# A four-layer attention and expert kernel: projections and a bias as fp16 halves, the last output norm and the first input norms on VectorE, and a re-laid step order

## The chip, the cores and the metric

One core of a Trainium2 chip runs the whole program. The metric is device microseconds of one execution, the median of several runs. The engines are TensorE (PE; its weight loads are listed as PEld), VectorE (DVE), ScalarE (ACT), GpSimd (POOL) and SyncE (SP), which issues the transfers. Each engine works through its own instruction list in order, and semaphores tie the lists together.

## The reference

Sixteen samples x of 128 tokens by 128 channels pass through four residual layers; each layer normalises its input first. `ctx_1024` holds 77 context tokens per sample. Cut to what matters:

```python
x = x + softmax(norm(x) @ ctx.T) @ ctx                       # layer A
x = x + moe_attention(norm(x))                               # layer B: 2 of 4 experts mix Wq, Wk, Wv; 16 heads; Wo
x = x + rope_cross_attention(norm(x), ctx, Wq, Wk, Wv, Wo)   # layer C: 16 heads of 8 channels
# layer D, with x its input after the norm
attn = causal_attention(x, Wq, Wk, Wv)                       # 16 heads
y = x + layernorm(attn, ln1_g, ln1_b)
combine = softmax over the top 2 of y @ gate_W, scattered to 8 experts
h = relu(einsum('nd,edf->enf', y, W1) + b1)                  # 8 experts, 512 wide
eo = einsum('enf,efd->end', h, W2) + b2
out = y + layernorm(einsum('ne,end->nd', combine, eo), ln2_g, ln2_b)
# and the layer's own residual: the result is x + out
```

## The kernel before, in words

The sixteen samples form eight jobs of two samples each (`SPS` 2, `JOBS` 8). Five lanes (`LANES`) each hold the buffers of one job; jobs 0 to 4 run in the lanes' first round (g = 0), jobs 5 to 7 in lanes 0 to 2 again. A sixth strand, `MOE`, runs the experts of the jobs one after the other, and a seventh, `PRE`, prepares the expert weights once.

A lane's way (`way`) is a fixed list of steps: norms (`ln1`, `ln2`), hops of the kind "TensorE into a PSUM bank, then another engine reads it" (`A.xT`, `C.q`, `D.qk`, `D.v`, `D.cT` ...), stackings of the heads (`stack`), score passes with a maximum (`M`), exponentials (`E`), weighted sums (`PV`) and the choice of experts (`top`). The string `ORDER` (836 digits) says which strand takes its next step, and `TAKEN` which of the eight PSUM banks each step uses. Every engine walks the same list of steps in the same order and does its own part of each, so `ORDER` sets the order on all engines at once.

What the change touches:
- A norm: VectorE computes mean and variance (`ln1`, L1021, L1024); GpSimd adds epsilon (L1159), subtracts the mean (L1160), takes the power -1/2 (L1163) and multiplies (`ln2`, L1167).
- C.xT and D.xT: TensorE transposes the normed x into PSUM (L539), ScalarE copies it to the f32 tile xnT (L801). C.q and D.qk: two f32 products of 256 columns with weights out of `pk` (L576, L577). D.v: two f32 products of 128 columns (L580). The profile counts each f32 product as two instructions.
- The choice in D: VectorE brings the logits to SBUF (D.lg), GpSimd ranks them, VectorE makes the weights `comb` (`weigh`, L921 to L944) while GpSimd makes the low half of y, `ylo` (L1206), at the same step. D.cT transposes comb (L608), VectorE copies it to combT (L1008).
- An expert strand: `moe_start` multiplies combT by the second bias in f32 (L734); 16 steps `moe` each compute two units of the first layer as three fp16 products of halves (L743 to L745) and, two steps later, the second layer (L681 in f32, L690 and L694 from halves). ScalarE applies bias and relu (L884); VectorE rounds every other unit (L1098) and GpSimd makes its low half (L1203; VectorE, L1101, in the last job). VectorE sums experts into acc (L1014).
- The output norm (`moe_end`, `moe_out`): VectorE moments, GpSimd four small operations (L1127 to L1130), ScalarE normalises acc into zF (L825), GpSimd multiplies by g2 and adds base (L1214, L1216), SyncE stores.
- At A.pT of the first round GpSimd clears and sets the value tile of the lane (L1171, L1173). ScalarE and VectorE split W1 into halves (`split`, L851, L1088).

## Time and profile before

| | us |
|---|---|
| median of 3 runs | 480.44 (479.44 to 483.3) |
| the profiled execution | 480.46 |
| its span, first to last instruction | 478.7 |
| busy: PE / DVE / ACT / POOL | 444.1 / 347.1 / 338.6 / 264.2 |
| mean granted TensorE clock, share of full | 0.967 |

Times in the rows count from the span's start. A timeline row gives start, length, engine, source line, operation and tiles (buffer numbers left out); in brackets stands how long the engine had been idle and what ended that. A row of stretches gives the stretch, its length, then the busy time and the instruction count of PE, PEld, DVE, ACT and POOL, the granted TensorE clock, the share of the DMA engines and GB/s. Matmuls are pipelined: a row's length includes the way through the array, so what one costs in a stream is the distance from its start to the next start.

### The profile page before, as it was taken

How to read it: one execution, taken by the hardware profiler on the slowest of the kernel's cores; microseconds unless marked ns; L12 is line 12 of the kernel's file. 1: busy time of each engine (PE TensorE's matmuls, PEld its weight loads, DVE VectorE, ACT ScalarE, POOL GpSimd, SP SyncE). 2: the span in 40 equal slices, each digit the busy share in tenths (PEclk: the TensorE clock that was granted, in tenths of full speed). 3: DMA queues.
4: the chain of work that ended last, by engine and by line, in shares of the span. 5: the costliest groups of instructions: out<-in, count | busy, mean ns of one | idle time of the engine just before them, and what ended most of it. 6: DMA issues, size and time to landing. Idle time of an engine off the chain costs nothing.

```text
span 478.7 us, 18876 instructions
## 1 busy us (share of the span) xinstructions
PE 444.1 (93%) x7733; PEld 369.8 (77%) x7733; DVE 347.1 (73%) x1041; ACT 338.6 (71%) x830; POOL 264.2 (55%) x512
## 2 busy tenths in 40 slices
PE   6879988988989999999999999999999999999893
PEld 4646565766666988788888888898898889889793
DVE  2688997887878688698975697757826948456563
ACT  2467777868967876976779868877687585665452
POOL 6794352141238586568474367484455766677302
PEclk9778998989999999999999999999999999999898
DMA  6930000000000000000000000000000000000000
GB/s 188 395 135 2 9 3 9 9 4 3 3 3 14 3 14 3 14 3 3 12 3 15 3 3 1 14 3 2 3 14 3 3 14 3 1 13 2 12 1 12
DMA packets 7948, 11.45 MB, mean 24 GB/s; under 512 B 600, under 2 KB 7224, under 8 KB 7480
## 3 DMA queue, kind: packets, MB, share of 16 engines
q1 hardware_dynamic: 7864, 10.24, 6.4%
q8 instruction: 63, 1.03, 0.9%
q14 instruction: 21, 0.17, 0.1%
HBM read 9.19 MB, written 1.05 MB: 21 GB/s over the span
## 4 chain that ended last, share of the span: by engine, by line
PE 69%; DVE 15%; POOL 4%; ACT 4%; issue 4%; SPq 1%; DMA 1%; POOLq 0%; DVEq 0%; ACTq 0%
PE bk L681 10%; PE bk L670 8%; PE bk L743 5%; PE bk L690 5%; PE bk L745 5%; PE bk L744 5%; DVE m L1083 4%; PE bk L656 4%; PE bk L694 3%; PE bk L649 3%; PE bk L626 2%; ACT w1f L863 2%; PE bk L530 2%; PE bk L590 2%; PE bk L576 2%
## 5 line engine op out<-in xcount | busy, mean ns | idle before, releaser
L884 ACT ACTIVATE hT<-bk,pk 128x256 f32<-128x256 f32 x256 | 107.2, 481 | 38.0 <-PE bk L745 37.2
L863 ACT ACTIVATE w1f<-bk 128x512 f32<-128x512 f32 (+1 forms) x192 | 98.7, 603 | 25.0 <-PE bk L656 24.4
L1203 POOL TENSOR_TENSOR w2f<-hT,w2f 128x256 f16<-128x256 f32 x112 | 75.6, 680 | 65.8 <-DVE w2f L1098 65.8
L1083 DVE TENSOR_REDUCE m<-bk 128x4 f16<-128x512 f32 (+1 forms) x192 | 105.5, 616 | 8.6 <-PE bk L656 8.3
L681 PE MATMUL bk<-w2f,hT 128*128 128x128 f32 x512 | 79.7, 278 | 0.0
L1098 DVE CAST w2f<-hT 128x256 f16<-128x256 f32 x128 | 45.9, 361 | 40.9 <-ACT hT L884 39.9
L743 PE MATMUL bk<-yhi,w1hi 128*128 128x256 f16 x256 | 70.6, 276 | 0.3 <-DVE acc L1014 0.2
L745 PE MATMUL bk<-yhi,w1lo 128*128 128x256 f16 x256 | 70.3, 274 | 0.0
L744 PE MATMUL bk<-ylo,w1hi 128*128 128x256 f16 x256 | 70.2, 274 | 0.0
L681 PEld LDWEIGHTS bk<-w2f,hT 128*128 128x128 f32 x512 | 67.6, 192 | 2.0 <-ACT hT L884 0.3
L670 PE MATMUL bk<-w1f,val 128*32 128x128 f32 (+1 forms) x1536 | 53.1, 281 | 1.2 <-ACT w1f L863 1.1
L656 PE MATMUL bk<-qk 32*128 32x128 f16 (+2 forms) x1536 | 46.1, 215 | 4.5 <-ACT w1f L863 1.9
L670 PEld LDWEIGHTS bk<-w1f,val 128*32 128x32 f32 (+1 forms) x1536 | 40.8, 112 | 9.3 <-issue 4.2
L1014 DVE SCALAR_TENSOR_TENSOR acc<-bk,comb,acc 128x128 f32<-128x128 f32 x128 | 38.4, 341 | 6.5 <-PE bk L694 6.4
L656 PEld LDWEIGHTS bk<-qk 32*128 32x128 f16 (+1 forms) x1536 | 32.8, 98 | 12.6 <-issue 9.0
L690 PE MATMUL bk<-w2hi,w2f 128*128 128x128 f16 x256 | 42.5, 220 | 0.0
L846 ACT ACTIVATE qk<-bk 128x512 f16<-128x512 f32 x72 | 37.8, 601 | 6.6 <-PE bk L626 6.4
L1159 POOL TENSOR_SCALAR ve<-mv 128x2 f32<-128x2 f32 x40 | 9.5, 237 | 54.6 <-DVE mv L1024 54.5
L694 PE MATMUL bk<-w2hi,w2f 128*128 128x128 f16 x256 | 35.3, 219 | 0.4 <-POOL w2f L1203 0.2
L690 PE MATMUL bk<-w2f 128*128 128x128 f16 x192 | 31.7, 219 | 0.0
L743 PEld LDWEIGHTS bk<-yhi,w1hi 128*128 128x128 f16 x256 | 25.7, 100 | 7.8 <-issue 2.9
L1163 POOL TENSOR_TENSOR rstd<-ve,neghalf 128x2 f32<-128x2 f32 x40 | 29.0, 726 | 0.0
(162 smaller groups left out, 971.6 us busy)
## 6 DMA issues: line engine op xcount, KB each, us to landing
w1f<-in_w SPq DMA_DIRECT2D x1, 2048.0 KB, 14.1
w2f<-in_w SPq DMA_DIRECT2D x1, 2048.0 KB, 17.1
pk<-in_pack SPq DMA_DIRECT2D x1, 1690.0 KB, 7.6
xin<-in_x SPq DMA_DIRECT2D x8, 128.0 KB, 2.3
out<-outb SPq DMA_DIRECT2D x8, 128.0 KB, 1.8
ctxT<-in_turned SPq DMA_DIRECT2D x8, 77.0 KB
cin<-in_ctx SPq DMA_DIRECT2D x8, 77.0 KB
hf<-in_half SPq DMA_DIRECT2D x1, 416.0 KB, 9.7
```

What stands on the lines that cost most here:

```text
L656: last = mm(o, qs if q_first else ks, ks if q_first else qs, start=q_first and L != "D", stop=L != "D" or t == NT - 1)
L670: last = mm(o[32 * t:32 * t + 32, (2 * i + a) * T:(2 * i + a + 1) * T], val[s][0:nk, m, SHIFT * r:SHIFT * r + 32], probs[0:nk, ring(n, q), ...
L681: last = mm(o[:, i * D:(i + 1) * D], hT[:, k % HRING, i * T:(i + 1) * T], w2f[:, k, :], start=c == 0 and i == 0, stop=False, skip_group_ch ...
L690: mm(o[:, i * D:(i + 1) * D], hi[:, i * T:(i + 1) * T], w, start=False, stop=False, skip_group_check=True)
L694: last = mm(o[:, i * D:(i + 1) * D], lo[:, i * T:(i + 1) * T], w2hi[:, k // 2, :], start=False, stop=c == CH - 1, skip_group_check=True)
L743: mm(o[:, m * W:(m + 1) * W], hi, yhi[s][:], start=True, stop=False)
L744: mm(o[:, m * W:(m + 1) * W], hi, ylo[s][:], start=False, stop=False)
L745: last = mm(o[:, m * W:(m + 1) * W], lo, yhi[s][:], start=False, stop=True)
L863: act.activation(probs[0:nk, ring(n, q), :], bank(g, st, q)[0:nk, :], ACT.Exp, scale=SCALE[L]).then_inc(s_exp, 1)
L884: act.activation(hT[:, k % HRING, :], bank(g, st)[:, m * W:(m + 1) * W], ACT.Relu, bias=P("b1")[:, k:k + 1]).then_inc(s_relu, 1)
L1083: dve.tensor_reduce(m8[s][:, i, NT * q:NT * (q + 1), 0], bank(g, st, q)[:, 0:NT * nk].rearrange("p (t k) -> p t k", t=NT), X_AXIS, ALU.max ...
L1203: pool.tensor_tensor(hlo(u), hT[:, k % HRING, :], hhi(u), ALU.subtract).then_inc(s_hlo, 1)
```

## The change

- **Projections as halves.** C.q, D.qk and D.v become three fp16 products each in place of one in f32: high by high, weight high by x low, weight low by x high. ScalarE writes the high half of x at C.xT and D.xT straight into the tile of xnT seen as fp16, and VectorE, which did nothing at these steps, subtracts it from PSUM for the low half. Two new `PRE` steps `proj` split the weights once (ScalarE rounds, VectorE subtracts in place).
- **Second bias as halves.** GpSimd writes three parts of comb (high, high, low) into `halved`, one fp16 transpose of 96 columns turns them (D.cT), and one fp16 product with `b2s` (high, low, high of the bias on 96 partitions) replaces the f32 one. A new `PRE` step `bias` makes b2s; the load of the bias grows from 16 to 96 partitions.
- **Last output norm.** Only for the last job: VectorE subtracts the mean and multiplies by g2, then multiplies by rstdF and adds base; GpSimd makes rstdF alone, ScalarE nothing. zF shares its memory with outb, so the other jobs' norm on ScalarE waits for the store before.
- **First norms.** For norm A of the first round (`by_dve`) VectorE subtracts and scales in one operation per sample; GpSimd adds epsilon and takes the power.
- **The memset** of the value tile moves on GpSimd from A.pT to B.hid.
- **ORDER and TAKEN** are new (839 digits: three more steps).

```diff
-    "0004110001404022141010011234234202466610610123066200130140642362401200134233110024102042103020100232"
+    "0120410021403104201401240213406301342310223666064101066402100206616041210042313100421020214002201300"
...
+HALVES = ((0, 0), (0, 1), (1, 0))
...
-        return [("split", lane, n) for n in range(SPLITS)] + [("part", lane, n) for n in range(PARTED)]
+        return [("proj", lane, n) for n in range(2)] + [("split", lane, n) for n in range(SPLITS)] + [("part", lane, n) for n in range(PARTED)] + [("bias", lane)]
...
+        b2s = sb("b2s", [96, SPS * D], F16)
...
+        xparts = [t[:].bitcast(F16).rearrange("p (h w) -> p h w", h=2) for t in xnT]
+        whi = sb("whi", [128, 5 * D], F16)
...
-        combT = per_lane(sb, "combT", [SPS * E1, T])
+        halved = per_lane(sb, "halved", [128, 3, 32], F16)
+        combT = per_lane(sb, "combT", [96, T], F16)
...
-        zF = sb("zF", [128, SPS, D])
         outb = sb("outb", [128, SPS, D])
+        zF = outb
...
+        def by_dve(g, N):
+
+            return N == "A" and g == 0
...
-                    a, b = ("wq", "wqp") if h == "C.q" else ("dq", "dk")
-                    mm(o[:, 0:W], P(a), xnT[s][:], start=True, stop=True)
-                    last = mm(o[:, W:2 * W], P(b), xnT[s][:], start=True, stop=True)
+                    if g == 0:
+                        pe.wait_ge(s_wparts, 2 if h == "C.q" else 4)
+                    for n in range(2):
+                        a = n if h == "C.q" else 2 + n
+                        for k, (wh, xh) in enumerate(HALVES):
+                            last = mm(o[:, n * W:(n + 1) * W], wparts(wh, a), xparts[s][:, xh, :],
+                                      start=k == 0, stop=k == 2)
                 elif h == "D.v":
                     for i in range(SPS):
-                        last = mm(o[:, i * D:(i + 1) * D], xnT[s][:, i * T:(i + 1) * T], P("dv"),
-                                  start=True, stop=True)
+                        for k, (wh, xh) in enumerate(HALVES):
+                            last = mm(o[:, i * D:(i + 1) * D], xparts[s][:, xh, i * T:(i + 1) * T],
+                                      wparts(wh, 4), start=k == 0, stop=k == 2)
...
                 elif h == "D.cT":
-                    pe.wait_ge(s_comb[s], g + 1)
-                    last = pe.transpose(o[0:SPS * E1, 0:T], comb[s][:].rearrange("p i e -> p (i e)"), ident)
+                    pe.wait_ge(s_y16[s], 2 * g + 1)
+                    last = pe.transpose(o[:].bitcast(F16)[0:96, 0:T],
+                                        halved[s][:].rearrange("p n e -> p (n e)"), ident16)
...
-                    last = mm(o[:, 0:SPS * D], combT[s][:], b2f[:], start=True, stop=True)
+                    last = mm(o[:, 0:SPS * D], combT[s][:], b2s[:], start=True, stop=True)
...
+                elif h in ("C.xT", "D.xT"):
+                    act.activation(xparts[s][:, 0, :], o[:, 0:W], ACT.Copy).then_inc(s_hi[s], 1)
+                    return
...
+                elif kind == "proj":
+                    src, hi, lo = proj_of(st[2])
+                    act.wait_ge(s_const, N_CONST * 16)
+                    after(act, s_wparts, 2 * st[2])
+                    act.activation(hi, src, ACT.Copy).then_inc(s_wparts, 1)
...
+                elif kind == "bias":
+                    act.wait_ge(s_moe, N_MOE * 16)
+                    act.activation(b2s[:], b2f[:], ACT.Copy).then_inc(s_b2, 1)
...
+                elif h in ("C.xT", "D.xT"):
+                    dve.wait_ge(s_hi[s], turn(ROUNDED, g, h))
+                    dve.tensor_tensor(xparts[s][:, 1, :], o[:, 0:W], xparts[s][:, 0, :], ALU.subtract
+                                      ).then_inc(s_read[s], 1)
...
+                elif kind == "ln2" and by_dve(g, st[2]):
+                    N = st[2]
+                    dve.wait_ge(s_rstd[s], 2 * norm(g, N))
+                    for i in range(SPS):
+                        last = dve.tensor_scalar(normed(s, N)[:, i, :], norm_source(s, N)[:, i, :], mv[s][:, i, 0:1],
+                                                 rstd[s][:, i:i + 1], ALU.subtract, ALU.mult)
+                    last.then_inc(s_xn[s], 1)
...
+                    dve.tensor_tensor(lo, src, hi, ALU.subtract).then_inc(s_wparts, 1)
...
+                    dve.tensor_tensor(b2s[32:64, :], b2f[32:64, :], b2s[32:64, :], ALU.subtract).then_inc(s_b2, 1)
...
                     moments(acc, statsF, mvF).then_inc(s_mvF, 1)
+                    if g == JOBS - 1:
+                        dve.wait_ge(s_mvF, g + 1)
+                        dve.wait_ge(s_store, 16 * g)
+                        for i in range(SPS):
+                            last = dve.scalar_tensor_tensor(out=zF[:, i, :], in0=acc[:, i, :], scalar=mvF[:, i, 0:1],
+                                                            in1=R("g2"), op0=ALU.subtract, op1=ALU.mult)
+                        last.then_inc(s_zF, 1)
+                        dve.wait_ge(s_zF, g + 1)
+                        dve.wait_ge(s_base[g % LANES], g // LANES + 1)
+                        dve.wait_ge(s_rstdF, g + 1)
+                        for i in range(SPS):
+                            last = dve.scalar_tensor_tensor(out=outb[:, i, :], in0=zF[:, i, :],
+                                                            scalar=rstdF[:, i:i + 1], in1=base[g % LANES][:, i, :],
+                                                            op0=ALU.mult, op1=ALU.add)
+                        last.then_inc(s_outb, 1)
...
-                    pool.tensor_tensor(normed(s, N)[:], norm_source(s, N)[:],
-                                       mv[s][:, :, 0].unsqueeze(2).to_broadcast((128, SPS, D)), ALU.subtract)
+                    if not by_dve(g, N):
+                        pool.tensor_tensor(normed(s, N)[:], norm_source(s, N)[:],
+                                           mv[s][:, :, 0].unsqueeze(2).to_broadcast((128, SPS, D)), ALU.subtract)
...
-                elif kind == "ln2":
+                elif kind == "ln2" and not by_dve(g, st[2]):
...
-                elif kind == "hop" and st[2] == "A.pT" and g == 0:
+                elif kind == "hop" and st[2] == "B.hid" and g == 0:
                     pool.memset(val[s][:], 0.0).then_inc(s_val[s], 1)
...
                 elif kind == "top" and st[2] == "D":
+                    pool.wait_ge(s_comb[s], g + 1)
+                    wide = comb[s][:].rearrange("p i e -> p (i e)")
+                    if g == 0:
+                        link(pool.memset(halved[s][:], 0.0))
+                    pool.tensor_copy(halved[s][:, 1, 0:SPS * E1], wide)
+                    link(pool.tensor_copy(halved[s][:, 0, 0:SPS * E1], wide))
+                    pool.tensor_tensor(halved[s][:, 2, 0:SPS * E1], wide, halved[s][:, 0, 0:SPS * E1], ALU.subtract
+                                       ).then_inc(s_y16[s], 1)
                     pool.tensor_tensor(ylo[s][:], yT[s], yhi[s][:], ALU.subtract).then_inc(s_y16[s], 1)
...
-                    scales(mvF, veF, rstdF, shiftF).then_inc(s_rstdF, 1)
-                elif kind == "moe_out":
+                    if g == JOBS - 1:
+                        root(mvF, veF, rstdF).then_inc(s_rstdF, 1)
+                    else:
+                        scales(mvF, veF, rstdF, shiftF).then_inc(s_rstdF, 1)
+                elif kind == "moe_out" and g < JOBS - 1:
```

How the order moves, at three places. GpSimd at the start of the program, `mv`, `ve`, `rstd`, `xn` and `val` with the lane's number; before:

```order
L1159 TENSOR_SCALAR ve0<-mv0 128x2
L1160 TENSOR_TENSOR xn0<-xin0,mv0 128x256
L1163 TENSOR_TENSOR rstd0<-ve0,neghalf 128x2
L1167 TENSOR_TENSOR xn0<-xn0,rstd0 128x256
L1159 TENSOR_SCALAR ve4<-mv4 128x2
L1160 TENSOR_TENSOR xn4<-xin4,mv4 128x256
L1163 TENSOR_TENSOR rstd4<-ve4,neghalf 128x2
L1159 TENSOR_SCALAR ve1<-mv1 128x2
L1160 TENSOR_TENSOR xn1<-xin1,mv1 128x256
L1163 TENSOR_TENSOR rstd1<-ve1,neghalf 128x2
L1167 TENSOR_TENSOR xn1<-xn1,rstd1 128x256
L1171 MEMSET val0 128x1024
```

And after:

```order
L1241 TENSOR_SCALAR ve0<-mv0 128x2
L1246 TENSOR_TENSOR rstd0<-ve0,neghalf 128x2
L1241 TENSOR_SCALAR ve1<-mv1 128x2
L1246 TENSOR_TENSOR rstd1<-ve1,neghalf 128x2
L1241 TENSOR_SCALAR ve2<-mv2 128x2
L1246 TENSOR_TENSOR rstd2<-ve2,neghalf 128x2
L1241 TENSOR_SCALAR ve4<-mv4 128x2
L1246 TENSOR_TENSOR rstd4<-ve4,neghalf 128x2
L1241 TENSOR_SCALAR ve3<-mv3 128x2
L1246 TENSOR_TENSOR rstd3<-ve3,neghalf 128x2
L1241 TENSOR_SCALAR ve0<-mv0 128x2
L1243 TENSOR_TENSOR xn0<-xin0,mv0 128x256
```

What moved: all five lanes' first norms stand ahead of the first second norm, with two operations each instead of four, and the value memsets are later.

VectorE from the scores of lane 2's layer B (`m82`) to the rounded query of lane 0's layer C (`hl0`); before:

```order
L1083 TENSOR_REDUCE m82<-bk6 128x4
L1083 TENSOR_REDUCE m82<-bk1 128x4
L1083 TENSOR_REDUCE m82<-bk2 128x4
L954 TENSOR_TENSOR qkf0<-bk6,pk 128x256
L955 TENSOR_TENSOR rope20<-bk6,pk 128x256
L980 TENSOR_TENSOR qkf0<-qkf0,rope20 128x256
L907 TENSOR_TENSOR lg3<-bk3,pk 128x8
L912 TENSOR_REDUCE lmax3<-lg3 128x2
L913 TENSOR_TENSOR lsub3<-lg3,lmax3 128x8
L1063 TENSOR_TENSOR hl0<-qkf0,hl0 128x256
```

And after:

```order
L1139 TENSOR_REDUCE m82<-bk5 128x4
L1021 TENSOR_TENSOR xnT0<-bk3,xnT0 128x256
L952 TENSOR_TENSOR lg3<-bk4,pk 128x8
L957 TENSOR_REDUCE lmax3<-lg3 128x2
L958 TENSOR_TENSOR lsub3<-lg3,lmax3 128x8
L1122 TENSOR_TENSOR hl4<-qkf4,hl4 128x2x256
L999 TENSOR_TENSOR qkf0<-bk7,pk 128x256
L1000 TENSOR_TENSOR rope20<-bk7,pk 128x256
L1029 TENSOR_TENSOR qkf0<-qkf0,rope20 128x256
L1119 TENSOR_TENSOR hl0<-qkf0,hl0 128x256
```

What moved: the low half of x (L1021) stands new between the score reductions and the C.q rotation (L999, L1000), and the choice of lane 3 (lg3) has come ahead of it.

GpSimd at lane 2's choice of experts (`qkf2` are its ranks); before:

```order
L1144 TENSOR_TENSOR qkf2<-qkf2,pk 128x128
L1145 TENSOR_TENSOR qkf2<-qkf2 128x128
L1203 TENSOR_TENSOR w2f<-hT,w2f 128x256
L1167 TENSOR_TENSOR wc4<-wc4,rstd4 128x256
L1206 TENSOR_TENSOR ylo2<-qk2,yhi2 128x256
L1196 TENSOR_TENSOR wc2<-xin2,qk2 128x256
L1198 TENSOR_TENSOR base2<-wc2,rw 128x256
```

And after:

```order
L1226 TENSOR_TENSOR qkf2<-qkf2,pk 128x128
L1227 TENSOR_TENSOR qkf2<-qkf2 128x128
L1241 TENSOR_SCALAR ve4<-mv4 128x2
L1243 TENSOR_TENSOR wc4<-xin4,mv4 128x256
L1246 TENSOR_TENSOR rstd4<-ve4,neghalf 128x2
L1250 TENSOR_TENSOR wc4<-wc4,rstd4 128x256
L1292 MEMSET halved2 128x96
L1293 CAST halved2<-comb2 128x16
L1294 CAST halved2<-comb2 128x16
L1295 TENSOR_TENSOR halved2<-comb2,halved2 128x16
L1297 TENSOR_TENSOR ylo2<-qk2,yhi2 128x256
L1286 TENSOR_TENSOR w2f<-hT,w2f 128x256
```

What moved: a whole norm of lane 4 stands between the ranks and the choice, and three copies of the weights (`halved2`, the first time with a memset) stand ahead of the low half of y.

## Rows read from the trace of the kernel before

**Rows 1.** Stretches, us: length; busy of PE, PEld, DVE, ACT, POOL; clock; DMA

```profile
0.00:24.00 24.00, 18.40 (x99) 13.77 (x100) 10.62 (x57) 8.29 (x32) 17.05 (x43) 0.85 0.85 292
...
24.00:36.00 12.00, 8.46 (x87) 5.47 (x89) 10.76 (x34) 7.95 (x20) 11.31 (x23) 0.78 0.38 133
...
24.00:149.30 125.30, 108.36 (x2277) 79.16 (x2275) 106.70 (x277) 97.22 (x231) 54.07 (x114) 0.93 0.05 17
...
149.30:470.70 321.40, 317.35 (x5359) 276.88 (x5359) 228.44 (x702) 232.22 (x566) 190.31 (x351) 0.99 0.02 7
```

**Rows 2.** Timeline of the tail: start us, length us, engine, line, operation, tiles

```profile
470.77 0.61 DVE L1014 SCALAR_TENSOR_TENSOR acc<-bk,comb,acc 128x128 f32<-128x128 f32 x2 [0.67 <-PE bk L694]
...
471.93 0.25 DVE L1024 BATCH_NORM_AGGREGATE mvF<-statsF 128x2 f32<-128x6 f32 x2
...
472.57 0.22 POOL L1128 TENSOR_SCALAR veF<-mvF 128x2 f32<-128x2 f32 x1
472.87 0.71 POOL L1129 TENSOR_TENSOR rstdF<-veF,neghalf 128x2 f32<-128x2 f32 x1
...
475.64 0.72 POOL L1216 TENSOR_TENSOR outb<-outb,base 128x256 f32<-128x256 f32 x1
```

**Rows 3.** Timeline of TensorE, one expert step of the last-but-one job

```profile
424.77 0.27 PE L743 MATMUL bk<-yhi,w1hi 128*128 128x256 f16 x1
...
425.88 0.22 PE L690 MATMUL bk<-w2hi,w2f 128*128 128x128 f16 x1
425.93 0.22 PE L690 MATMUL bk<-w2lo,w2f 128*128 128x128 f16 x1
...
426.21 0.27 PE L743 MATMUL bk<-yhi,w1hi 128*128 128x256 f16 x1
426.32 0.27 PE L744 MATMUL bk<-ylo,w1hi 128*128 128x256 f16 x1
```

**Rows 4.** Timeline of TensorE, projections of one job and a bias step

```profile
324.27 0.71 PE L580 MATMUL bk<-pk,xnT 128*128 128x128 f32 x4
324.82 0.60 PE L576 MATMUL bk<-xnT,pk 128*128 128x256 f32 x2
...
325.68 0.27 PE L743 MATMUL bk<-yhi,w1hi 128*128 128x256 f16 x1
...
445.06 0.69 PE L734 MATMUL bk<-b2f,combT 16*128 16x256 f32 x2 [1.56 <-DVE combT L1008]
445.69 0.28 PE L743 MATMUL bk<-yhi,w1hi 128*128 128x256 f16 x1
```

**Rows 5.** Instruction groups by line, 149.3 to 470.7: count | busy us, mean ns

```profile
L576 PE MATMUL bk<-xnT,pk 128*128 128x256 f32 x18 | 5.7, 398 | 0.0
...
L580 PE MATMUL bk<-pk,xnT 128*128 128x128 f32 x24 | 4.0, 289 | 0.0
```

**Rows 6.** Chain of waits: start us, length us, what

```profile
298.09 1.01 PE bk L670 x32
```

**Rows 7.** VectorE groups: one line (ns min/median/max), one form by count, busy, mean

```profile
L1063 DVE TENSOR_TENSOR hl<-qkf,hl x8: 412/416/427, 68.6 to 327.7; 128x256 f16<-128x256 f32 x8
...
L1083 DVE TENSOR_REDUCE m<-bk 128x4 f16<-128x308 f32 x24 | 9.7, 475 | 1.2 <-PE bk L656 1.2
```

**Rows 8.** GpSimd at the start: timeline of both engines, then one line

```profile
28.68 1.12 DVE L1088 TENSOR_TENSOR w1lo<-w1f,w1hi 128x512 f16<-128x512 f32 x1 [0.30 <-ACT w1hi L851]
...
29.21 1.16 POOL L1163 TENSOR_TENSOR rstd<-ve,neghalf 128x2 f32<-128x2 f32 x1
...
L1160 POOL TENSOR_TENSOR xn<-xin,mv x24: 608/612/668, 4.1 to 315.5; 128x256 f32<-128x256 f32 x24
```

**Rows 9.** Timeline of VectorE at a top-two choice, then a TensorE group

```profile
222.94 0.29 DVE L921 TENSOR_REDUCE rank<-qkf 128x16 f32<-128x128 f32 x1
...
224.20 0.18 DVE L944 TENSOR_TENSOR comb<-picked,lmax 128x16 f32<-128x16 f32 x1
...
L694 PE MATMUL bk<-w2hi,w2f 128*128 128x128 f16 x256 | 35.3, 219 | 0.4 <-POOL w2f L1203 0.2
```

75 lines of the change are left out of this document (48 added, 27 removed).

## Prediction

> **What bounds the kernel now.** I read the busy time by stretch first, since one average over the whole span hides two regimes. From the first expert bias of job 0 (149.3 us) to the last expert product (470.7 us) TensorE is busy for 317.4 of 321.4 us, and no other engine for more than 232.2 [rows 1]. There TensorE is the bound, and what it no longer has to stream comes off the end almost one for one. Before that, from 24.0 to 149.3 us, no engine is full: TensorE 108.4, VectorE 106.7 and ScalarE 97.2 of 125.3 us [rows 1]. Five lanes pass through engines that each work in program order, and VectorE is the one without much room: 85% over the whole stretch, 10.76 of 12 us in its first slice. GpSimd has 11.31 of 12 us busy in that same slice, and under half of the stretch later. Then comes the tail: after the last expert sum on VectorE (470.77 us) nothing is hidden, and each operation up to the store is on the path [rows 2].
>
> The profiled execution took 480.46 us and the median of the three runs is 480.44, so one sum serves for both. About 1% (4.8 us) is what a measurement of this kernel can tell from no change.
>
> **The tail.** Before: the mean and variance are there at 471.93 + 0.25 = 472.18; GpSimd does four small operations, ScalarE two, GpSimd two wide ones, and the output is complete at 475.64 + 0.72 = 476.36, which is 4.18 us [rows 2]. After: GpSimd does only the variance + epsilon (0.22) and the power (0.71), with about 0.1 between each; VectorE subtracts and scales by g2 meanwhile and then has two operations of the kind that took 0.61 for the pair at 470.77 [rows 2]. So 0.1 + 0.22 + 0.1 + 0.71 + 0.1 + 0.61 = 1.8 us instead of 4.2: **-2.4**. The store behind it is the same.
>
> **TensorE's savings in the bound stretch.** An expert step shows what an fp16 product costs in a stream: 0.11 us for 256 columns (426.21 to 426.32) and 0.055 for 128 (425.88 to 425.93) [rows 3]. An f32 pair of 256-column projections (L576, L577) holds the engine from 324.82 to 325.68, 0.86 us; as six fp16 products it takes 6 x 0.109 = 0.65, so 0.21 less [rows 3, 4]. The 18 instructions of L576 in the stretch are two per hop, nine hops [rows 5]: 9 x 0.21 = 1.9. The value projection D.v (L580) takes 324.27 to 324.82, 0.55; as six 128-column products 0.33; its 24 instructions are six hops: 6 x 0.22 = 1.3 [rows 3 to 5]. The bias product that opens each job (L734) holds 0.63 us in f32 (445.06 to 445.69) [rows 4] and becomes one fp16 product of 256 columns, 0.11. I take 0.45 of the 0.52, because part of the 0.63 follows the wait in front of it and may stay; eight times that is 3.6. The transpose D.cT becomes fp16 too; I count nothing for it. Sum **-6.8**.
>
> **The order.** Step for step the new order stands close to the old. Ahead of the first expert bias it has everything that stood there before, and in addition the last weighted sum of job 1's D attention (32 products, 1.01 us of TensorE [rows 6]), a D norm of job 2, one C score pass of job 3 and a C stacking of job 4. Work of TensorE that moves from the full stretch into the one with gaps is gained: **-1.0** for the weighted sum alone. Between C.xT and C.q, and between the top-two choice of D and its transpose, most jobs now have more steps of others than before, which is cover for the two longer chains below.
>
> **The front (to 149.3 us) gets more VectorE work.** Each C.xT and D.xT now needs a second half on VectorE (256 columns out of PSUM). The nearest row is the same subtraction out of SBUF, 0.42 us [rows 7]. Seven of the sixteen hops lie in front (16 less the nine above): 2.9 us. Splitting the projection weights and the bias is three subtractions of 256, 384 and 256 columns, 0.42, about 0.55 and 0.42: 1.4. The C score pass brought forward has four reductions of 0.475: 1.9 [rows 7]. Together 6.2 us. The ten new norm operations (two for each of five lanes; 128 columns each, so at most the 0.42 of twice the width) fall into the first 24 us, where VectorE is busy for 10.6 [rows 1], and I count them as covered (4.2 us if that cover were gone). ScalarE's three new roundings are covered by its 28 us of idle time, and the bias load, grown from 16 to 96 KB, is not used before 149 us.
> Against it stand two reliefs. GpSimd loses two operations of 0.61 us per lane [rows 8], 6.1 us in all, in the part where it is nearly full, and the memsets of the value tiles go behind the second norm; I count half, 3 us. And C.q and D.qk come 0.21 us sooner in seven hops, 1.5 us.
> From both sides: if VectorE's idle time takes all the new work, the front is 4.5 us shorter; if none of it and no relief counts, 6.2 longer. VectorE is 85% busy, so I pass on 85% of 6.2, 5.3, less 4.5: **+1**.
>
> **GpSimd at the top-two choice of D.** It now waits for the weights (s_comb), writes three halves and only then the low half of y, and the low halves of the expert activations queue behind it. On VectorE the chain from ranks to weights takes 222.94 to 224.38, 1.44 us [rows 9]; three small operations at 0.25 are 0.75 more, by the 0.22 of the nearest [rows 2]. So GpSimd is held up for about 2.2 us in each of seven jobs under which expert products run. Today TensorE's low-half products (L694) wait for GpSimd 0.2 us in the whole run [rows 9], and an expert step is 1.44 us long (424.77 to 426.21 [rows 3]) with the halves used about two steps after they are made, so most of a hold is covered. Bounds 0 and 3 us; I take **+0.5**.
>
> **Sum:** 480.5 - 2.4 - 6.8 - 1.0 + 1 + 0.5 = **471.8 us**.
>
> **A rule against the change.** When a VectorE operation with both inputs in SBUF meets GpSimd, both get longer: the weight split at 28.68 took 1.12 us and the power beside it 1.16 [rows 8], where the power alone took 0.71 [rows 2], so 0.45 longer. The change puts thirteen such operations on VectorE (ten norms, three splits), just where GpSimd is fullest. The Trainium skill, "SBUF — State Buffer", section "Who interferes with whom", states that a VectorE instruction with two SBUF inputs contends with a GpSimd instruction that reads SBUF, and that one in a two-port mode locks GpSimd out for its whole length. By that rule the start gains nothing, which is the third rival below; the collision at 28.68 agrees with it.
>
> **The rivals.**
> - **The front shortens** by the whole 4.5 us: 480.5 - 10.2 - 4.5 = 465.8. For it speaks VectorE's idle 13 us before 24.0; against it, its 10.76 of 12 just after.
> - **VectorE sets the front** and takes all 6.2 us on: 480.5 - 10.2 + 6.2 + 0.5 = 477.0, which can't be told from no change. For it: the low half of x now stands in VectorE's queue between score reductions, and C.q waits behind whatever is ahead of it.
> - **The new VectorE work collides with GpSimd:** the relief of 3 us is gone and half of 13 x 0.45 us lies on the path: 471.8 + 3 + 2.9 = 477.7.
> - **Slower: expert products starve.** If VectorE reaches the weights late, by one set of four reductions (1.9 us), GpSimd is held 2.2 + 1.9 = 4.1 us, TensorE one step (1.44) less, 2.7 us in seven jobs: 471.8 - 0.5 + 18.7 = 490. It decides from 1.9 us per job (485.2 less 471.8, over seven). Against it: GpSimd is busy for only 190.3 of 321.4 us there [rows 1], and the new order leaves more between choice and transpose.
>
> **How the numbers follow.** My forecast has 0.58, the shorter front 0.15, VectorE as the bound of the front 0.14, the collisions 0.06, the starved products 0.07. The prediction is the forecast, 471.8. Below 466 and above 478.5 lie the starved case and the outer ends of the others, about 2 in 10: the range is 466 to 478.5, and its upper end takes in the bounds of the front and part of those of the hold. Faster by over 1% (below 475.6) are the first two, 0.73; within 1% the next two, 0.20; slower the last, 0.07.
>
> **What would show it.** Right: the last moments and the end of the output 1.8 us apart; six products of about 0.109 us in each C.q and D.qk hop; one product in the bias step; TensorE still over 98% busy from the first expert bias on, that stretch about 8 us shorter; the first expert bias near 150 us. Wrong: the first expert bias after 156 us or before 145, C.q waiting for the low half of x by over half a microsecond in many jobs, L694's successor waiting for GpSimd after each choice, or fp16 products with f32-like spacing.

## The result, and the profile after

The changed kernel takes 471.95 us (median; 470.73 to 473.81) beside 479.94 for the kernel before: a ratio of 0.9854, 95% interval 0.9817 to 0.989. Measured again it was 473.4 beside 479.19, ratio 0.9881 (0.9854 to 0.9908). So it is faster by 1.2 to 1.5%; 471.8 us were forecast. The sum forecast 8.7 us; the two comparisons gave 8.0 and 5.8.

The profiled execution took 472.13 us, span 470.3. The busy time by stretch, cut as in [rows 1] at the first expert bias (148.4) and the last expert sum (464.6); columns as there:

```profile
0.00:24.00 24.00, 19.10 (x113) 15.44 (x113) 13.84 (x68) 9.58 (x38) 11.76 (x33) 0.86 0.85 290
...
24.00:148.40 124.40, 103.61 (x2345) 75.40 (x2343) 110.40 (x292) 98.08 (x232) 55.41 (x118) 0.96 0.06 19
...
148.40:464.60 316.20, 308.11 (x5321) 271.02 (x5317) 230.33 (x705) 229.64 (x563) 195.29 (x376) 1.00 0.02 7
```

GpSimd has 11.76 us of work in the first 24 us in place of 17.05, VectorE 13.84 in place of 10.62 [rows 1]. In the bound stretch TensorE is busy for 308.1 of 316.2 us, 97.4%; it was 317.35 of 321.4. So 9.2 us of its work went and 4.0 of idle time came. A second trace of the kernel before, whose last job started at full clock (more on that at the end), has this bound stretch:

```profile
146.80:467.80 321.00, 315.97 (x5359) 275.92 (x5359) 228.25 (x703) 231.87 (x566) 190.19 (x351) 1.00 0.02 7
```

Against it the work of TensorE fell by 7.9 us and its idle time grew by 3.1 (5.0 to 8.1). Which waits grew is told by the TensorE groups of the changed kernel in the stretch 148.4 to 464.6 (count | busy us, mean ns | idle us before them and what ended it):

```profile
L713 PE MATMUL bk<-w2f,hT 128*128 128x128 f32 x512 | 79.2, 277 | 1.6 <-ACT hT L929 1.5
...
L726 PE MATMUL bk<-w2hi,w2f 128*128 128x128 f16 x256 | 35.3, 219 | 1.0 <-POOL w2f L1286 0.6 <-DVE w2f L1164 0.2
...
L565 PE MATMUL bk<-pk,xn 128*128 128x128 f32 x18 | 3.6, 281 | 0.5 <-POOL xn L1250 0.5
...
L632 PE MATMUL bk<-pk,qk 128*128 128x128 f32 x14 | 2.8, 280 | 1.3 <-DVE qk L1103 1.3
```

The transpose of y (L632) waits 1.3 us for VectorE, the first input of a layer (L565) 0.5 for GpSimd, the low halves (L726) 1.0, and the first products of the second layer (L713) 1.6, nearly all for ScalarE. In the second trace of before, the last two waited 0.4 and 0.9 us, and the first two not at all (0.0).

The tail, timeline, columns as in [rows 2]:

```profile
464.61 0.61 DVE L1063 SCALAR_TENSOR_TENSOR acc<-bk,comb,acc 128x128 f32<-128x128 f32 x2 [0.67 <-PE bk L726]
...
465.77 0.25 DVE L1073 BATCH_NORM_AGGREGATE mvF<-statsF 128x2 f32<-128x6 f32 x2
466.06 0.62 DVE L1179 SCALAR_TENSOR_TENSOR outb<-acc,mvF,rw 128x128 f32<-128x128 f32 x2
466.11 0.38 POOL L1211 TENSOR_SCALAR veF<-mvF 128x2 f32<-128x2 f32 x1 [22.51 <-DVE mvF L1073]
466.57 0.71 POOL L1212 TENSOR_TENSOR rstdF<-veF,neghalf 128x2 f32<-128x2 f32 x1
467.41 0.61 DVE L1186 SCALAR_TENSOR_TENSOR outb<-outb,rstdF,base 128x128 f32<-128x128 f32 x2 [0.74 <-POOL rstdF L1212]
```

From the last moments (465.77 + 0.25 = 466.02) to the complete output (467.41 + 0.61 = 468.02) it is 2.0 us; it was 4.18 [rows 2].

TensorE: the projections of one job, then the start of the last job:

```profile
319.31 0.39 PE L606 MATMUL bk<-xnT,whi 128*128 128x256 f16 x2
319.54 0.27 PE L606 MATMUL bk<-xnT,pk 128*128 128x256 f16 x1
...
319.87 0.27 PE L606 MATMUL bk<-xnT,pk 128*128 128x256 f16 x1
319.98 0.51 PE L635 MATMUL bk<-pk,qk 128*128 128x8 f32 x4
...
437.33 0.22 PE L639 MATMUL bk<-hf,halved 128*96 128x128 f16 x1
439.11 0.28 PE L767 MATMUL bk<-b2s,combT 96*128 96x256 f16 x1 [1.56 <-DVE combT L1057]
439.23 0.28 PE L776 MATMUL bk<-yhi,w1hi 128*128 128x256 f16 x1
...
441.09 0.27 PE L778 MATMUL bk<-yhi,w1lo 128*128 128x256 f16 x1
442.82 0.68 PE L713 MATMUL bk<-w2f,hT 128*128 128x128 f32 x4 [1.47 <-ACT hT L929]
```

The six products of a hop take 319.31 to 319.98, 0.67 us, where the pair in f32 took 0.86 [rows 4]; the bias step takes 439.11 to 439.23, 0.12 in place of 0.63 [rows 4]. But ahead of this bias step stands the same wait of 1.56 us as before, and at 442.82, at the first product of the second layer, one of 1.47 us follows.

### The profile page after: what moved, and what is told of

The parts are those of the page before. It is cut to its first block, busy times and chain, and to the rows that moved or that the text cites. A ratio compares the mean times of both kernels' runs of the same rounds, so it can differ in the third digit from the quotient of the medians.

```text
span 470.3 us, 19012 instructions
## 1 busy us (share of the span) xinstructions
PE 430.8 (92%) x7773; PEld 361.9 (77%) x7773; DVE 357.1 (76%) x1074; ACT 337.3 (72%) x831; POOL 263.6 (56%) x527
## 4 chain that ended last, share of the span: by engine, by line
PE 61%; DVE 19%; POOL 10%; ACT 5%; issue 3%; SPq 1%; DMA 1%; POOLq 0%; DVEq 0%; ACTq 0%
PE bk L713 9%; PE bk L702 7%; DVE m L1139 6%; PE bk L776 5%; PE bk L722 5%; PE bk L778 4%; PE bk L777 4%; PE bk L688 3%; PE bk L726 3%; ACT w1f L907 2%; PE bk L681 2%; PE bk L658 2%; PE bk L621 2%; PE bk L674 2%; PE bk L606 1%
## 5 line engine op out<-in xcount | busy, mean ns | idle before, releaser
L713 PE MATMUL bk<-w2f,hT 128*128 128x128 f32 x512 | 79.2, 277 | 1.6 <-ACT hT L929 1.5
L713 PEld LDWEIGHTS bk<-w2f,hT 128*128 128x128 f32 x512 | 67.2, 191 | 3.7 <-ACT hT L929 1.7
L726 PE MATMUL bk<-w2hi,w2f 128*128 128x128 f16 x256 | 35.3, 219 | 1.0 <-POOL w2f L1286 0.6
```

Source lines behind the costliest of these rows:

```text
L713: last = mm(o[:, i * D:(i + 1) * D], hT[:, k % HRING, i * T:(i + 1) * T], w2f[:, k, :], start=c == 0 and i == 0, stop=False, skip_group_ch ...
L726: last = mm(o[:, i * D:(i + 1) * D], lo[:, i * T:(i + 1) * T], w2hi[:, k // 2, :], start=False, stop=c == CH - 1, skip_group_check=True)
```

## The experiments

In five traces of kernels that share the changed kernel's back part (the changed kernel twice, e1, e4, e6) the bound stretch is 316.14 to 316.21 us, and the tail, from the last expert sum to the end of the span, 5.71 to 5.73 or, in e1, 7.88. The first expert bias, by contrast, lies between 145.1 and 149.7 in these five. So what scatters from one execution to the next is the front (the last section shows what goes with it). I therefore read stretch and tail from a trace, and take the front of every run as its span less these two; the mean comes with its standard error. For the kernel before I use the mean back part of its two traces (stretch 321.4 and 321.0, tail 7.9). The ratio in a row is to the runs of the kernel before that were taken together with it. The front of the kernel before was 147.8 us in one such group and 149.5 in another, so a difference of 1 us between fronts of different groups decides nothing, whatever the standard errors say.

| kernel | front | stretch | tail | median us | ratio to before, 95% |
|---|---|---|---|---|---|
| before | 148.4 ±0.2 | 321.2 | 7.9 | 479.2 | 1 |
| changed (with e1 and e7 for the front) | 148.9 ±0.3 | 316.2 | 5.7 | 471.95, 473.4 | 0.9854, 0.9881 |
| e1, tail undone | 148.5 ±0.9 | 316.2 | 7.9 | 474.53 | 0.9918 (0.9888 to 0.9949) |
| e2, bias in f32 | 147.6 ±0.3 | 318.4 | 5.7 | 473.31 | 0.9885 (0.9862 to 0.9908) |
| e3, projections in f32 | 150.2 ±0.4 | 317.6 | 5.7 | 475.47 | 0.9927 (0.9904 to 0.9951) |
| e4, norms on GpSimd | 151.2 ±0.6 | 316.2 | 5.7 | 474.48 | 0.9918 (0.9887 to 0.9949) |
| e6, memset back | 148.8 ±0.7 | 316.1 | 5.7 | 472.23 | 0.9864 (0.9827 to 0.9901) |
| e5, all of the code, old order | 170.0 ±0.4 | 332.0 | 5.7 | 509.59 | 1.0642 (1.0611 to 1.0673) |
| e8, e5 with projections in f32 | 155.6 ±0.4 | 326.8 | 5.7 | 489.96 | 1.02 (1.0166 to 1.0234) |
| e11, e8 with bias in f32 | 154.2 ±0.3 | 321.5 | 5.7 | 483.22 | 1.0071 (1.0036 to 1.0106) |
| e10, code of before, new order | 156.1 ±0.5 | 319.9 | 7.9 | 485.83 | 1.0106 (1.0067 to 1.0145) |
| e7, last job's start freed | 148.8 ±0.8 | 312.6 | 5.7 | 468.82 | 0.9794 (0.9759 to 0.983) |

**The changed kernel once more**, no edit.

> The changed kernel again, as the common measure for the others of this study: 472 us, 1.5% under the kernel before. The same places as in its first trace: first expert bias at about 148.4 us, last expert sum on VectorE at about 464.6 us, end of the span 5.7 us later.

It measured 473.4 us; the first expert bias at 147.5, the last sum at 463.7, the end 5.7 later. The stretch repeats to 0.04 us.

**The tail alone undone (e1).** The first condition stands in `moe_end` on VectorE and on GpSimd, the second in `moe_out` on ScalarE and on GpSimd.

```diff
-                    if g == JOBS - 1:
+                    if g == JOBS:
...
-                elif kind == "moe_out" and g < JOBS - 1:
+                elif kind == "moe_out":
```

> The changed kernel with the last output norm alone on the old path (ScalarE and GpSimd). My theory, that everything after the last moments lies bare: last moments to output complete 4.2 us again in place of 2.0, the rest as it was, so 474.1 us. Rival, that the store or the wait for the end hides a part: under 473 us.

The tail is 7.88 us in place of 5.71, the stretch the same: the norm on VectorE is worth 2.17 us, and the rival, that the store hides a part, is out. The median moved by 1.1 (473.4 to 474.53), inside the scatter of the front. GpSimd's row (timeline of e1):

```profile
463.07 0.22 POOL L1211 TENSOR_SCALAR veF<-mvF 128x2 f32<-128x2 f32 x1
```

**The bias alone in f32 (e2).** GpSimd's halves of comb and the split of the bias go with these lines.

```diff
-                    last = pe.transpose(o[:].bitcast(F16)[0:96, 0:T],
-                                        halved[s][:].rearrange("p n e -> p (n e)"), ident16)
+                    last = pe.transpose(o[0:SPS * E1, 0:T], comb[s][:].rearrange("p i e -> p (i e)"), ident)
...
-                    last = mm(o[:, 0:SPS * D], combT[s][:], b2s[:], start=True, stop=True)
+                    last = mm(o[:, 0:SPS * D], combT[s][:], b2f[0:SPS * E1, :], start=True, stop=True)
```

> The changed kernel with the second bias in f32 again (comb transposed in f32, no halves of comb on GpSimd, no split of the bias); its order kept. By the prediction's sum: eight products of 0.45 us more, the hold of 0.5 us gone: 475.1 us. By the trace of the changed kernel the last job's start is set by ScalarE and not by TensorE, so seven products of 0.49 and seven transposes of 0.1 count: 476 us less the hold. Rival, that the hold on GpSimd eats the saving: within 1 us of 472.

The stretch is 2.2 us longer, not 3.1 or more, and the front 1.3 ±0.4 shorter. Some 0.5 us of the 2.2 may come from the clock, which fell to half at the last job's start in this trace (last section). The median, 473.31, is within 0.1 us of the changed kernel's beside it (473.4), so the rival's sum holds. Its reason, the hold on GpSimd, is small: in this stretch TensorE waits for GpSimd's low halves 0.3 us in place of 0.6. That the halves of the bias cost 1.3 us in the front is not shown by the traces. In the changed kernel the first transpose of `halved` comes at 146.84, 1.6 us ahead of the first expert bias, and waits for no other engine. From the transposed copy at 57 us to the first expert bias, e2's trace gains 0.3 us on the second trace of the changed kernel. The rest lies ahead of that, where both kernels still take the same steps (the split of the bias comes at 127.5 us), so by these traces it is scatter.

**The projections alone in f32 (e3).** D.v, the copies at C.xT and D.xT and the split of the weights go back with these lines.

```diff
-                    for n in range(2):
-                        a = n if h == "C.q" else 2 + n
-                        for k, (wh, xh) in enumerate(HALVES):
-                            last = mm(o[:, n * W:(n + 1) * W], wparts(wh, a), xparts[s][:, xh, :],
-                                      start=k == 0, stop=k == 2)
+                    a, b = ("wq", "wqp") if h == "C.q" else ("dq", "dk")
+                    mm(o[:, 0:W], P(a), xnT[s][:], start=True, stop=True)
+                    last = mm(o[:, W:2 * W], P(b), xnT[s][:], start=True, stop=True)
```

> The changed kernel with C.q, D.qk and D.v in f32 again (no halves of x, no split of the projection weights), its order kept. Stretch from the first expert bias on: 3.2 us longer by the prediction's sum (1.9 and 1.3). Front by my theory (85% of VectorE's new work passed on): 1.5 us later products, 3.3 us less VectorE work, so the first expert bias at about 146.6 us and 473.4 us in all. Rival 1, that VectorE's idle time had taken the new work: first expert bias at about 149.9, 476.6 us. Rival 2, that VectorE sets the front: first expert bias at about 144.5, 471.3 us.

The front is 1.3 ±0.5 us longer with f32 products: rival 1 holds, VectorE's idle time took the low halves of x and the splits. The traces agree: against the first trace of the changed kernel about 1.2 us come between 74 us and the first expert bias, leaving out a stretch at half clock that e3 alone has there. The stretch grew by only 1.4 us. Its row (columns as in [rows 1]):

```profile
150.60:468.20 317.60, 310.82 (x5291) 273.32 (x5287) 227.24 (x696) 230.06 (x563) 195.32 (x376) 1.00 0.02 7
```

TensorE has 2.7 us more work than in the changed kernel, and 1.3 us less idle time (6.8 against 8.1): half of what it is spared it spends waiting.

**The first norms on GpSimd again (e4).**

```diff
-            return N == "A" and g == 0
+            return False
```

> The changed kernel with the first norms on GpSimd again (four operations each), the order kept. The stretch from the first expert bias to the last expert sum stays at 316.2 us and the tail at 5.7. My theory (half of 6.1 us of GpSimd work lay on the front's path): first expert bias 3 us later, 152 us as a mean over the runs in place of 149, 475 us in all. Rival 1 (ten operations on VectorE cost as much as they relieve): within 0.7 us of 149. Rival 2 (the moved work collides, so the move was a loss): below 148.

The front is 2.3 ±0.7 us longer, stretch and tail as they were. The norms on VectorE are a gain of that size, near my 3. It is there from the first transposed copy of x on (timeline of e4):

```profile
9.62 0.38 ACT L837 ACTIVATE xnT<-bk 128x256 f32<-128x256 f32 x1 [7.41 <-PE bk L565]
```

In the four other traces with these norms on VectorE (the changed kernel twice, e1, e6) that copy starts at 6.58 to 7.30.

**The memset back at A.pT (e6).**

```diff
-                elif kind == "hop" and st[2] == "B.hid" and g == 0:
+                elif kind == "hop" and st[2] == "A.pT" and g == 0:
```

> The changed kernel with the memsets of the value tiles on GpSimd at A.pT again, the order kept. Stretch 316.2 and tail 5.7 as they are. My theory (five pairs of memsets stand in front of second norms while GpSimd is nearly full): first expert bias 1 to 2 us later than the mean of 149. Rival, that they fill time in which GpSimd waits: within 0.7 us.

No difference in any of the three parts beyond the error (the front differs by 0.1 ±0.8): the rival holds.

**The old order under the new code (e5).** ORDER and TAKEN of the kernel before, with two `6` ahead of the first split and one behind the last part.

> The code of the changed kernel under the order and banks of the kernel before, with the three new preparing steps put in near where the changed kernel has them. Stretch: by the prediction's sum it loses the weighted sum brought forward, so 317.2 us. Rival, that the new order makes the 4 us of new waits of TensorE in the stretch (the transposes of y, the first layer-B input of a job, two after each choice): 317.2 less 2 to 3, so 314 to 315 us. Front: by the prediction 1.9 us of score reductions less on VectorE and 1 us of TensorE less, so 147 us as a mean over the runs; rival, that the longer hops need the new spacing: above 150. Tail 5.7.

Both expectations for the stretch fell, and of those for the front the rival (above 150) held, far beyond its number: 509.6 us, front 21 us longer than the changed kernel's, stretch 16 longer. The low half of x on VectorE (L1021 in this kernel), its groups of waiters (idle us, times):

```profile
L1021 DVE TENSOR_TENSOR xnT<-bk,xnT x16: 392/416/426, 74.4 to 411.9; 128x256 f16<-128x256 f32 x16
its engine sat idle before it (us, times) until:
  ACT xnT L834: 12.3, 7
who waited for it (us, times):
  PE bk L681: 5.9, 3
  PE bk L658: 2.2, 1
...
```

One such place, timeline:

```profile
111.80 2.46 DVE L1139 TENSOR_REDUCE m<-bk 128x4 f16<-128x512 f32 x4
...
112.14 0.38 ACT L834 ACTIVATE xnT<-bk 128x256 f16<-128x256 f32 x1
...
114.16 0.42 DVE L1021 TENSOR_TENSOR xnT<-bk,xnT 128x256 f16<-128x256 f32 x1
...
114.84 0.26 PE L681 MATMUL bk<-hl,hf 32*77 32x128 f16 x4 [2.62 <-DVE xnT L1021]
```

ScalarE has the high half at 112.52. VectorE is in a set of four score reductions whose row ends at 114.26, so the low half starts only at 114.16 and is done at 114.58. TensorE, whose next step is the score product for another lane's exponentials, starts at 114.84 after a wait of 2.62 us, and not for the data: it waits for the bank. In the kernel before, ScalarE alone read the bank of C.xT and D.xT; now VectorE reads it too, and the bank is free only after that. By TAKEN this bank (lane 0's D.xT) goes to lane 1's pass three steps later; the banks of lane 0's and lane 1's C.xT go to such a pass two steps later, and there TensorE waits 1.59 and 1.64 us. Under the new ORDER and TAKEN the banks of these three hops are asked for again four (lane 0's D.xT), nine and eight steps later. In the changed kernel the same instruction:

```profile
L1021 DVE TENSOR_TENSOR xnT<-bk,xnT x16: 408/412/426, 65.5 to 372.4; 128x256 f16<-128x256 f32 x16
its engine sat idle before it (us, times) until:
  ACT xnT L834: 2.5, 4
who waited for it (us, times):
  PE bk L674: 0.4, 1
```

VectorE stands idle 2.5 us in place of 12.3 before it, and TensorE's score products and stackings wait 0.4 in place of 8.1 (the two groups shown).

The three waits for the bank make 5.9 of the 14 us by which this front is longer than that of e8, which is e5 without the low halves (next). Most of the rest goes with TensorE's clock. Behind 24 us, e5 and then e8 (columns as in [rows 1]):

```profile
24.00:169.60 145.60, 120.22 (x2319) 88.25 (x2319) 112.47 (x311) 100.16 (x241) 58.06 (x128) 0.85 0.05 16
24.00:155.40 131.40, 110.02 (x2302) 81.40 (x2302) 110.36 (x302) 99.51 (x241) 57.95 (x128) 0.95 0.05 18
```

Of the 14.2 us between these rows TensorE is busy for 10.2 and idle for 4.0, though its products are, if anything, the cheaper ones [rows 3, 4]: the granted clock is 0.85 in place of 0.95. It was at half, among others, from 75 us on, behind the first of the three waits, from 116 us on, behind the third, and from 154 to 167 us, behind waits of 1.12 and 0.91 us for score maxima of VectorE. What made VectorE late at that last place was not found.

**The old order with projections in f32 (e8)** is e5 with the edit of e3.

> The changed code under the old order, but with C.q, D.qk and D.v in f32 again. With the halves it took 509.6 us. My theory now, that the low half of x, for which VectorE stands in its queue until the transpose and ScalarE's copy are done, is what the old order can't bear: about 480 us here, and the waits of 1.6 to 2.6 us of TensorE behind that line are gone. Rival, that the first norms or the halves of the weights of the experts are to blame: above 495 us.

490 us: of the 30 us by which e5 lies above the kernel before, 20 go with the projections' halves. The rest is not gone, and my 480 was too low. A place of the rest, the choice of experts in e8 (timeline):

```profile
303.60 0.40 DVE L976 TENSOR_TENSOR comb<-picked,lmax 128x16 f32<-128x16 f32 x1
...
303.93 0.67 POOL L1265 TENSOR_TENSOR w2f<-hT,w2f 128x256 f16<-128x256 f32 x1
...
305.46 0.27 POOL L1274 TENSOR_TENSOR halved<-comb,halved 128x16 f16<-128x16 f32 x1
...
305.88 0.23 PE L634 MATMUL bk<-hf,halved 128*96 128x128 f16 x1 [1.96 <-POOL halved L1274]
```

The weights are there at 304.00, but GpSimd is behind in its list and has the halves at 305.73, so the transpose waits 1.96 us.

**The old order with projections and bias in f32 (e11)** is e8 with the edit of e2.

> The changed code under the old order with both the projections and the second bias in f32 again, so that the first norms on VectorE, the tail and the memset are left of the change. Under the old order the f32 projections alone gave 490 us: a front of 155.4 us and a stretch of 326.8. My theory, that the halves of the experts' weights on GpSimd make what is left (transposes waiting 1.6 and 2.0 us for them): stretch 321 us, front 148 us, tail 5.7, so 477 us. Rival, that the first norms on VectorE do the harm in the front: stretch 321 us, front above 152 us, 481 us or more.

Stretch 321.5 us, as in the kernel before: the halves of the experts' weights (`halved`) made all of e8's 5.3 us there. The front comes down by only 1.4 ±0.5 to 154.2, so the rival holds for it: under the old order the first norms on VectorE go with a front 5.8 ±0.4 us longer than that of the kernel before (the moved memset and the shorter tail are also in this kernel; e6 showed no effect of the memset under the new order, and under the old one it was not tried alone). The place (timeline of e11):

```profile
14.50 0.62 POOL L1212 TENSOR_TENSOR xn<-xin,mv 128x256 f32<-128x256 f32 x1
...
15.86 0.61 POOL L1219 TENSOR_TENSOR xn<-xn,rstd 128x256 f32<-128x256 f32 x1
...
16.74 0.71 POOL L1215 TENSOR_TENSOR rstd<-ve,neghalf 128x2 f32<-128x2 f32 x1
...
17.49 1.01 DVE L1084 TENSOR_SCALAR xn<-xin,mv,rstd 128x128 f32<-128x128 f32 x2 [2.61 <-POOL rstd L1215]
...
18.42 0.52 DVE L988 TENSOR_REDUCE nmA<-bk 128x2 f32<-128x154 f32 x2
...
19.59 0.71 PE L571 MATMUL bk<-pk,qk 128*77 128x128 f32 x2 [3.12 <-ACT qk L818]
```

GpSimd does a whole second norm (14.50 to 16.47) before the root of the next first norm (16.74). VectorE stands before the norm for 2.61 us, the maxima of A.s stand behind it in its queue (18.42), ScalarE's exponentials behind those, and TensorE waits 3.12 us. Against the second trace of the kernel before, which takes the same steps in the same order, ScalarE's transposed copies of x are 4.5 us late at 21 us and 8.1 at 39; from 64 us to the first expert bias they stay 7 to 8 late. So the loss is made at the start, most of it ahead of 39 us. The low clock has a part in it: the granted clock is 0.52 from 12 to 24 us and 0.50 from 24 to 36, where it was 0.57 and 0.87 in that trace of before.

**The new order under the code of before (e10).** ORDER less its first two and its last `6`, and TAKEN of the changed kernel.

> The code of the kernel before under the order and banks of the changed kernel (without the three new preparing steps). Theory A, that the new order is good in itself: 476 us or less. Theory B, that it only makes room for the new steps of the code: within 1% of the kernel before, 475 to 484 us. Theory C, that it costs where the new steps are missing: above 484 us. The tail is 7.9 us as before.

Theory C: slower by 1.1%, 5 us above the runs of the kernel before taken with it (480.81). The stretch is 1.3 us shorter, the front 7.7 longer (6.6 against the front of those runs).

**The kernel before once more**, no edit.

> The kernel before once more, for a second trace of it: if its back part is as regular as that of the changed kernel (316.17, 316.21, 316.21 us in three traces), the stretch from the first expert bias to the last expert sum is 321.4 us and the tail 7.9 again, and only the front differs from 149.3. If not, the front of the kernel before can't be worked out from its spans.

A single run of 477.56 us: stretch 320.96, tail 7.89. So it is not as regular as the changed kernel, by half a microsecond, and the table takes the mean.

**The last job's start freed (e7).** In ORDER the last D.cT stands one step earlier, ahead of the `moe_end` of job 6, and their two banks change places in TAKEN. VectorE does the first half of the output norm (mean and g2) for job 6 too, at `moe_end`, and the second half (`finish`) at `halve` 2 of job 7; ScalarE copies the bias product into acc (`begin`) behind the activations of `moe` 1.

```diff
-                    if g == JOBS - 1:
+                    if g >= JOBS - 2:
...
+                    if g == JOBS - 1 and st[2] == 2:
+                        finish(g - 1)
...
+                    if g == JOBS - 1 and st[2] == 1:
+                        begin(g)
```

> The changed kernel with the start of the last job freed: the transpose of its weights ahead of the end of the job before, that job's output norm on VectorE in two parts, ScalarE's copy of the bias product behind the first two activations. In the trace of the changed kernel TensorE waits there 1.56 us for the copy of the weights and 1.47 us for the first activations. My theory, that both are held by VectorE's and ScalarE's order alone: stretch 316.2 less 3.0, 313.2 us, tail 5.7, so 3 us under the changed kernel. Rival 1, that the first halves then come late on VectorE: 314 to 315 us. Rival 2, that another chain ends as late: 316 us.

312.6 us of stretch, 3.6 less; 468.82 us, ratio 0.9794 (0.9759 to 0.983). It beats both kernels. The start of the last job there (timeline):

```profile
434.52 0.22 DVE L1063 COPY combT<-bk 96x128 f16<-96x128 f16 x1
...
436.01 0.28 PE L726 MATMUL bk<-w2hi,w2f 128*128 128x128 f16 x2
436.12 0.27 PE L767 MATMUL bk<-b2s,combT 96*128 96x256 f16 x1
...
437.77 0.61 DVE L1197 SCALAR_TENSOR_TENSOR outb<-acc,mvF,rw 128x128 f32<-128x128 f32 x2
...
438.20 0.61 PE L713 MATMUL bk<-w2f,hT 128*128 128x128 f32 x4
```

The bias product follows the last low half by 0.11 us, and no wait is left up to the second layer (438.20).

## Why the forecast held, and where its steps did not

The time came out as forecast, inside the range, but several of its steps missed, by amounts that partly cancel. By the table the change is worth 6.7 us (tail 2.2, stretch 5.0, front -0.5) where the sum had 8.7, and the kernel before takes 479 to 480 us where the sum began at 480.5. That 471.95 stands beside 471.8 is therefore luck in the last 2 us.

- **The tail: right.** -2.4 forecast, -2.17 measured. The missing 0.2 is in the rows: the variance + epsilon took 0.38 us where 0.22 was assumed.
- **TensorE's savings: right in size, wrong in what they buy.** 6.8 and 1.0 us of TensorE work were to leave the stretch; 7.9 left it (second trace of before). The step that failed is "what it no longer has to stream comes off the end almost one for one". Only 4.8 to 5.3 us came off. The rest became waits: 1.3 us at the transpose of y, about 0.6 each at ScalarE's first activations and at the low halves, 0.5 at a first input; together 3.0 of the 3.1. Not all of them are waits that slower products had covered. The code of before under the new order (e10) already waits 0.8 us at the transpose of y. With the projections in f32 (e3) that wait is 0.7 and the one at the first input 0.2, so 0.6 and 0.3 came with the faster projections. Of the 1.0 at the low halves 0.6 is for GpSimd, and 0.3 where the bias has no halves (e2, e10): so the hold on GpSimd, forecast as +0.5 and the only one of these waits in the sum, cost TensorE some 0.3. e3 shows the same with one part: 2.7 us of work, 1.4 of time.
- **The last bias product buys nothing.** In the kernel before and in the changed one the last job's first product of the second layer waits for a chain of moments, GpSimd's root and ScalarE's norm and copy. I had counted this eighth product like the others. e7 removed the chain and gained 3.6 us.
- **The order: the term right, the reading wrong.** The -1.0 was for TensorE's work moved out of the stretch, and e10 bears it out: its stretch is 1.3 us shorter. But I saw "step for step the new order stands close to the old", and on the old code it costs 5 us, on the new code it gains 37 (509.6 to about 472). The sum took the new steps as if any order near the old one could bear them; that the new one does is nothing that the prediction worked out. The low half of x was priced as 0.42 us of VectorE's time, and not as a second reader that holds a bank of PSUM until its turn comes in VectorE's queue. The second rival had this queue, but as a wait of C.q. Under the old order the low halves and their steps go with 14 us of front (e5 against e8): 5.9 are waits for the bank, and most of the rest is time at the lower clock. The new order and TAKEN let these banks rest longer; no run has the one without the other, so which of the two does it is not shown. What the table moved there I had not read: I compared steps, not banks. The Trainium skill, "PSUM — Partial Sum Buffer", section "Engine vs sequencer instructions", says that the queues of ScalarE, VectorE and GpSimd are strict FIFO. The traces agree: in e5 the low half of x began 1.64 us after ScalarE was done (112.52 to 114.16), as soon as the reductions ahead of it ended.
- **The front: +1 forecast, +0.5 ±0.4 measured, by the wrong terms.** "85% passed on" failed: the halves of x shorten the front by 1.3 (e3), where the sum had them lengthen it. The relief of GpSimd was right, 2.3 for 3 (e4), and comes from the norms alone; the memset gives nothing (e6). But it holds for the new order only: under the old one the same norms go with a front 5.8 us longer (e11). Missing was the bias, 1.3 in the front by the means of e2, of which the traces place only 0.3. The three together are -2.3 to -3.3, so some 3 ±1 us of the front would lie in the order itself. e10, where the new order lengthens the front of the old code, points the same way, but this was not taken apart.
- **The rivals.** VectorE as the bound of the front, and the front shorter by 4.5, are both out by its +0.5. Starved expert products are out: the low halves wait 1.0 us in all. The collision is real but small, and the prediction counted too many: of its "thirteen such operations" the ten norms read one tensor each, and GpSimd's power beside two of them in the changed kernel (5.49 us) took 0.79 us, beside two others (6.48) 0.71, as alone. Only the three splits have two inputs in SBUF; a power beside splits (27.10) took 1.02. In the tail of the changed kernel GpSimd's L1211 took 0.38 us beside a VectorE operation with two inputs in SBUF, and in e1, where VectorE stands idle, 0.22. The rule of the Trainium skill that was weighed ahead, "SBUF — State Buffer", section "Who interferes with whom", agrees with this pair. The loss at the start that stood as the third rival, 5.9 us, did not come, as e4 shows a gain there.

Among the signs named ahead, first bias near 150 us, products at 0.11 us and no long waits of C.q came true. Over 98% busy in the stretch did not (97.4%), nor the stretch 8 us shorter (5.3 by the first pair of traces, 4.8 by the second).

## What to carry to other kernels

Price a new step on an engine that works in order by where it stands and by what it holds until its turn (a bank, a value the next engine needs), not by its length alone: here the same code took 472 or 510 us by order and banks. When the bounding engine is spared work, ask at each place which wait the work had covered; here TensorE's idle time grew by about 40% of what it was spared (3.1 of 7.9 us). And look at the back part and the front apart: where one repeats to 0.1 us, a trace measures terms that vanish in the scatter of the whole.

## What the hardware showed that was not expected

- The scatter between executions lies almost wholly in the front. Over the runs of the kernels that share it (the changed kernel, e1, e7) the first expert bias came between 145 and 151 us, while the stretch behind it repeated within 0.07 us in five traces. It goes with TensorE's clock: in e1 the shortest run (span 469.2 us) had a mean granted clock of 0.988 and the longest (475.2) 0.968, in the second set of the changed kernel 0.989 at 469.5 and 0.969 at 473.2. The traces show steps of it. From 57 us to the first expert bias the five run alike, but for one step of 1.4 us in three of them, at about 75 us in the first trace of the changed kernel and between 93 and 99 us in the second one and in e6. In each case the granted clock is at half there, and in e1 and e4, which lack the step, it is 1.00. The rest of the scatter is made ahead of 57 us.
- At the start of the last job, after the wait of 1.56 us, the granted clock fell to half in the profiled execution of the kernel before and stayed at full in its second trace and in the changed kernel. It fell in the traces of e2 (0.50 from 441.4 us on) and e8 (from 456.6) too, around the same wait. Windows of the kernel before (columns as in [rows 1]; the clock is the third number from the end):

```profile
446.00:448.00 2.00, 2.00 (x15) 1.50 (x14) 0.00 (x0) 1.42 (x4) 0.93 (x3) 0.66 0.00 0
448.00:450.00 2.00, 2.00 (x11) 1.53 (x10) 1.73 (x3) 2.00 (x6) 1.90 (x3) 0.50 0.00 0
```

At half clock the expert products of that start took 0.21 us each (446.70 to 446.91 and on) in place of 0.11 and filled the time in which, at full clock, TensorE waits for ScalarE (0.9 us in the second trace). The stretch was 0.5 us longer with the dip than without.
